# Attention on TensorE: turned-score banks filled ahead of score banks, the turned output and the small products between the two mask fills

### What does this kernel compute?

```python
# a0, on the layer-normed x: B, T, C = 16, 256, 128; H = 16 heads, D = 8
scores = jnp.einsum('bhtd,bhsd->bhts', q, k) * D ** (-0.5) + bias[None]   # bias: ALiBi and causal mask
attn = jax.nn.softmax(scores, axis=-1)
out = jnp.einsum('bhts,bhsd->bhtd', attn, v)
x = x + jnp.einsum('btc,dc->btd', out.transpose(0, 2, 1, 3).reshape(B, T, C), Wo)
# a1: the same with biases in the projections, no ALiBi, and
#     mask = (j <= i) & (j >= i - 32)
```

### What does the change do?

Three things move in TensorE's order. In each half step the mask of the turned scores is filled ahead of that of the scores, and the ring hands out its three buffers in that order (this decides which reader each fill waits for). The small products of a step are issued in the next step, between its first two mask fills. The wait for the readers of `misc` and the turned output move from behind the first half's products to between the two mask fills of the second half, so the first values product now comes ahead of them. No product is added, left out or resized, and the orders of the other engines stay.

```diff
--- before.py
+++ after.py
@@ -190,7 +190,7 @@
         slot_of, held_before, held, fills = {}, {}, {}, 0
         for s in steps:
             for half in range(2):
-                for kind, u in (("s", s), ("t", s - LEAD)):
+                for kind, u in (("t", s - LEAD), ("s", s)):
                     if has(u):
                         slot = slot_of[kind, u, half] = fills % SLOTS
                         if slot in held:
@@ -495,22 +495,32 @@
                 pe.matmul(misc[:, 0:SEQ], wq[:, :], xt[:, :], start=True, stop=True)
                 pe.matmul(misc[:, SEQ:2 * SEQ], wk[:, :], xt[:, :], start=True, stop=True).then_inc(qk_done, 1)
 
-            def fill(s, half):
-
-
-                u, w = s, s - LEAD
+            def mask_scores(u, half):
+
                 if has(u):
                     s_ps = ring[slot_of["s", u, half]]
                     freed("s", u, half)
                     for j in range(2):
                         pe.matmul(s_ps[:, j, cfg.s_at + cfg.mask_at:cfg.s_at + cfg.mask_at + cfg.mask_width], ident_bf[:, :], mask_s[:, :],
                                   start=True, stop=False, skip_group_check=True)
+
+            def mask_turned(w, half):
+
                 if has(w):
                     t_ps = ring[slot_of["t", w, half]]
                     freed("t", w, half)
                     for j in range(2):
                         pe.matmul(t_ps[:, j, cfg.t_at:cfg.t_at + cfg.mask_width], ident_bf[:, :], mask_t[:, :],
                                   start=True, stop=False, skip_group_check=True)
+
+            def products(s, half):
+
+
+                u, w = s, s - LEAD
+                if has(u):
+                    s_ps = ring[slot_of["s", u, half]]
+                if has(w):
+                    t_ps = ring[slot_of["t", w, half]]
                 for late in (1, 0):
                     if has(u):
                         b, g = u // GROUPS, u % GROUPS
@@ -575,17 +585,8 @@
                 if r % 4 == 3:
                     after(pe, qk_ready, batches(t + 3))
 
-            for s in steps:
+            def small_products(s):
                 t, w = s // 4, s - LEAD
-                fill(s, 0)
-                misc_read(s - 1)
-                if has(w - 2):
-                    turn_output(w - 2)
-                if has(w - 1):
-                    probs_values(w - 1, 0)
-                fill(s, 1)
-                if has(w - 1):
-                    probs_values(w - 1, 1)
                 if has(w - 2):
                     pe.wait_ge(attn_ready, w - 1)
                 if s % 4 == 0 and 0 <= t - 1 < BATCH:
@@ -600,6 +601,24 @@
                     turn_x(t + 2)
                 if s % 4 == 3 and 0 <= t + 2 < BATCH:
                     queries_keys(t + 2)
+
+            for s in steps:
+                w = s - LEAD
+                mask_turned(w, 0)
+                small_products(s - 1)
+                mask_scores(s, 0)
+                products(s, 0)
+                if has(w - 1):
+                    probs_values(w - 1, 0)
+                mask_turned(w, 1)
+                misc_read(s - 1)
+                if has(w - 2):
+                    turn_output(w - 2)
+                mask_scores(s, 1)
+                products(s, 1)
+                if has(w - 1):
+                    probs_values(w - 1, 1)
+            small_products(steps[-1])
```

### What does the profiler show before the change?

The page is one execution under the profiler, slowest core; times in us unless marked ns, Lnnn a source line. Parts: engine busy times, 40 slices in busy tenths (PEclk is TensorE's granted clock), DMA queues, the critical chain, the costliest instruction groups (busy, mean ns, idle before and its releaser), DMA issues. The chain is left out here.

```text
span 1457.5 us, 29041 instructions
## 1 busy us (share of the span) xinstructions
PE 1174.0 (81%) x10121; PEld 855.0 (59%) x10121; DVE 775.8 (53%) x2238; ACT 660.0 (45%) x1396; POOL 517.7 (36%) x672
## 2 busy tenths in 40 slices
PE   3999999976899999974999969999999411099991
PEld 2555555535688878754888835555554311099990
DVE  3566656524566666543566445555553313067773
ACT  2466666544555555521433325555555311065550
POOL 3422233005555555413333033223310155735551
PEclk9999999997899999996999959999999555599996
DMA  4543234202455445516920034322330011122216
GB/s 145 196 157 122 105 132 141 82 2 103 167 169 171 170 160 171 169 58 208 335 87 1 1 123 145 113 103 104 124 128 7 3 33 34 49 74 75 74 56 184
DMA packets 96927, 163.31 MB, mean 112 GB/s; under 512 B 10616, under 2 KB 69184, under 8 KB 90320
## 3 DMA queue, kind: packets, MB, share of 16 engines
q1 hardware_dynamic: 86608, 141.60, 29.0%
q0 software_dynamic: 8672, 19.07, 4.2%
q10 hardware_dynamic: 1504, 0.79, 0.2%
HBM read 81.88 MB, written 79.00 MB: 110 GB/s over the span
## 5 line engine op out<-in xcount | busy, mean ns | idle before, releaser
L384 DVE TENSOR_REDUCE a_seg_max<-a_ring 128x6 f32<-128x768 f32 (+1 forms) x256 | 219.6, 858 | 196.2 <-PE a_ring L521 196.2
L328 ACT ACTIVATE a_probs<-a_ring 128x768 f32<-128x768 f32 (+1 forms) x256 | 186.5, 729 | 191.4 <-PE a_ring L531 191.4
L265 POOL TENSOR_TENSOR a_qk_rows<-a_qk,a_qk_rows 128x256 fp32r<-128x256 f32 x64 | 45.3, 728 | 340.3 <-ACT a_qk_rows L301 340.3
L521 PE MATMUL a_ring<-a_strips 31*128 31x256 f32 x1024 | 135.8, 344 | 4.6 <-DMA a_strips<-strip_scratch 4.6
L531 PE MATMUL a_ring<-a_strips 32*128 32x256 f32 x1024 | 129.3, 330 | 0.2 <-DMA a_strips<-a_neg_max_t 0.2
L551 PE MATMUL a_o_ps<-a_probs,a_v_aug 128*32 128x128 f32 (+2 forms) x2048 | 126.3, 319 | 0.0
L521 PEld LDWEIGHTS a_ring<-a_strips 31*128 31x128 f32 x1024 | 80.7, 194 | 67.2 <-issue 61.3
L506 PE MATMUL a_ring<-a_mask_s,ident_bf 128*128 128x256 bf16 (+1 forms) x512 | 108.5, 296 | 0.1
L512 PE MATMUL a_ring<-a_mask_t,ident_bf 128*128 128x256 bf16 (+1 forms) x512 | 102.8, 283 | 4.4 <-DVE a_seg_max L384 2.5
L1865 POOL DMA_INDIRECT returned<-ffn_y_rows,ffn_back_index x78 | 74.6, 957 | 82.0 <-DVE ffn_y_rows L2052 69.8
L893 POOL DMA_INDIRECT moa_q_pick<-query_rows,moa_q_index x64 | 63.4, 991 | 97.9 <-issue 89.4
(11 more groups left out here) (335 smaller groups left out, 3007.3 us busy)
## 6 DMA issues: line engine op xcount, KB each, us to landing
a_strips<-strip_scratch SPq DMA_DIRECT2D x32, 1024.0 KB, 4.8
strip_scratch<-a_qk_rows SPq DMA_DIRECT2D x96, 256.0 KB, 2.8
slots<-blank SPq DMA_DIRECT2D x8, 2210.0 KB, 20.6
query_rows<-moa_q_rows SPq DMA_DIRECT2D x32, 512.0 KB, 3.1
moa_masks<-mask_scratch SPq DMA_DIRECT2D x16, 1024.0 KB, 5.8
moa_band_in<-band_scratch SPq DMA_DIRECT2D x32, 192.0 KB, 3.0
ffn_slot_in<-slots SPq DMA_DIRECT2D x39, 130.0 KB, 2.2
band_scratch<-moa_band SPq DMA_DIRECT2D x16, 256.0 KB, 3.8
```

The source lines that it names most:

```text
L328: act.activation(probs[u % 2][:, lo:lo + 2, :], ring[slot_of["t", u, half]][:, :, cfg.t_at:cfg.t_at + W], ACT.Exp, scale=scale).then_inc(p ...
L384: dve.tensor_reduce(seg_max[:, lo:lo + 2, u % GROUPS, :], src, mybir.AxisListType.X, ALU.max, negate=True).then_inc(s_reduced, 1)
L521: mm = pe.matmul(s_ps[:, j, (1 - late) * SEQ:(2 - late) * SEQ], rows[:, 0, late * P:(late + 1) * P], rows[:, 1, :], start=False, stop=(lat ...
```

### How fast was the old version?

| | before |
|---|---|
| median of 3 runs | 1466.58 us (1463.94 to 1467.27) |
| profiled execution: its time, its span | 1459.29 us, 1457.5 us |
| TensorE busy | 1174.0 us (81%) |
| TensorE weight loads busy | 855.0 us (59%) |
| VectorE busy | 775.8 us (53%) |
| ScalarE busy | 660.0 us (45%) |
| 100 to 160 us (inside `a0`): TensorE, VectorE, ScalarE busy | 56.63, 35.86, 36.47 of 60 us |
| 940 to 1000 us (inside `a1`): the same | 56.83, 34.15, 32.38 of 60 us |
| granted TensorE clock in both stretches | 1.00 |

### Did it help?

The kernel needs nearly the same time, 0.46% less.

| | before | after |
|---|---|---|
| median of 20 runs | 1465.24 us (1459.50 to 1470.87) | 1458.72 us (1452.88 to 1465.48) |
| ratio | | 0.9954, 95% interval 0.9940 to 0.9968 |
| profiled execution: time, span | 1459.29, 1457.5 us | 1461.13, 1459.3 us |

The kernel got faster by about 6.5 us (0.46%); 1476 us and "slower" had been forecast. The two profiled executions do not show this gain, since the one of before is among the fastest of its kernel and the one of after among the slower ones of its own.

A forecast was written before the change was run, and what follows sets the result against it. The prediction took TensorE's own order to set the end in both attentions (busy 56 of 60 us). Waits won -30, late exponential +29, short waits +10 gave +9 us: 1476 us, between 1455 and 1492 us.

The forecast's parts named there:

- "slower": Sign forecast for the whole kernel: +9 us to 1476 us, chance 0.62 slower, against 0.24 faster and 0.14 within 0.2%.
- The mechanism of the loss: Queries-and-keys step, once per batch: second score mask waits for ScalarE's late exponential, half step ends 0.9 us later.
- the 29 us of the prediction: Total cost of the late exponential after queries and keys, about 29 us with 32 batches over both layers.
- the other side of the sum: TensorE's gain from shorter waits in both attentions: 30 us won at first, another 10 us of it taken back.
- 30 us as won from waits: TensorE: 30 of 53 us, from turned output waiting for ScalarE's misc copies (36) and turned mask for VectorE's maxima (17).
- 10 us as lost again to short waits for exponentials: Step after queries and keys: ScalarE late again through copies of maxima and attention, taking back 10 us.
- The two further waits for exponentials: Step after queries and keys: two more short waits on exponentials, 0.1 to 0.4 us.

### Why was the prediction wrong?

**The main cause of the measured outcome.** The kernel got 0.46% faster because one of the three parts, moving the turned output (and its wait for the readers of the shared PSUM bank) between the two mask fills of the second half, wins 2.1%, and the swapped ring order gives most of that back. With the turned output alone moved the kernel took 1431.79 us against 1463.36 us; with the ring order alone swapped 1480.68 us against 1464.84 us; with both moves and the old ring 1432.56 us, so that the swap on top of them costs 26 us. Moving the small products alone made the kernel slower (1474.43 us); beside the moved turned output it makes no difference that these runs can tell (1432.56 against 1431.79 us). That the sum came out a little faster, and not slower as forecast, is due, by the estimate below, to a part of the win that is no wait: in its new place the turned output makes a half step 0.15 us shorter (1.92 to 1.77 us).

**The mechanism of the loss was right, and so was its size.** The prediction said that the second score mask would wait for the exponential of the same step, that this exponential is late once per batch because ScalarE first makes four copies for queries and keys, and that this step would end 0.9 us later. The step went from 4.33 to 5.19 us, with a wait of 1.27 us at the mask. Putting two of those copies behind the exponential took the step to 4.01 us and the kernel from 1458.72 to 1429.47 us, so the late exponential is worth 29 us here. That this equals the 29 us of the prediction is chance in part: the prediction took 32 times the 0.9 us by which the step got longer than before (measured, 27 us), and this run took away the whole wait, 1.18 us a step, while some of its steps began to wait for a DMA. The Trainium skill, in the opening table of "TensorE: Matmul & The Clock Gate", lists ScalarE's queue as a strict FIFO; the trace agrees: the exponential, whose turned scores had been ready since about 95.0 us, started at 96.28 us, only at the end of two of the copies, which began at 95.23 us and took 1.15 us together.

**The step that failed was the other side of the sum: it had no term for the order of the matmuls itself.** The prediction booked 30 us as won from waits and 10 us as lost again to short waits for exponentials, 20 us in all, or 0.6 us for each of 32 batches, and took the time of the matmuls as fixed. The three steps without the long wait won 1.04 us per batch (4.46, 4.49 and 3.80 to 4.16, 4.00 and 3.55 us). With 0.86 us lost in the fourth that leaves 0.18 us per batch in the first attention and 0.21 us in the second.

**What the order is worth.** A half step that waits for nobody fell from 1.92 to 1.77 us with the same matmuls in it (in the second attention from 1.81 to 1.66 us); with the turned output alone put back in the changed kernel it took 1.92 and 1.81 us again. Before, the turned output (128x128 weights) was issued between products with 31x128 weights and values products with 128x32 weights; ahead of each of the 128 first values products the weight load sat idle for 0.17 us, 21.6 us in all, with no other engine behind it. In the other three kernels with the turned output in its old place (ring order swapped, small products moved, and both) this line reads 21.6, 19.6 and 24.0 us; wherever it stands between the masks, 1.2 to 1.5 us. So the place of the turned output makes the difference. Why it costs less there is not shown as firmly, since no run changed the shape of the weights alone. The Trainium skill, "TensorEngine Tiling (Array Packing)", Key Properties, says that changing the tiling mode, not just the tile, drains TensorE. The traces agree as far as they go: the idle times without a releaser stand at changes of the weights' shape, 0.17 us from 128x128 to 128x32, 0.41 us from 128x32 back to the masks after the long values product, 0.21 us from the masks to the products; from the products to the values product or the turned output it is 0.13 us, and between masks and turned output, all 128x128, 0.06 us or less where no exponential is waited for.

**Sum for a batch.** Where an exponential ends last, a shorter order only makes the wait for it longer: with the turned output put back, the queries-and-keys step kept its 5.18 us, while the turned-input step went from 3.55 to 3.69 us. So I count the order only in the two steps whose second half has no such wait, turned input and values with projection: 0.15 us in the second half of each, and in the latter 0.09 us more (1.88 to 1.79 us from values to the next products) through the moved small products. That makes 0.39 us of the 1.04 us. The other 0.65 us are shorter waits, beside the 0.6 us that had been forecast. With the waits alone a batch would have got 0.2 us longer, about 7 us over 32 batches, which is what had been forecast (9 us); with 0.39 us from the order it got 0.18 us shorter. The order turned the sign. This is an estimate from medians of the steps in two traces: no run has the waits of the changed kernel without its order, and the ends of each attention run with other steps.

**A smaller miss.** The two further waits for exponentials were put at 0.1 to 0.4 us. The step behind queries and keys waits about 0.6 us (2.38 us between products against 1.77 us without a wait): there ScalarE copies maxima and attention first. More was lost than forecast, so more must have been won too, and that the net of 0.65 us lies near the 0.6 us forecast is in part luck.

**In the old ring order the win is mostly the hidden wait.** There the moved turned output won 1.20 us per batch between a step's first and second products, summed over its four steps (8.74 to 7.54 us). The waits in these four stretches, for readers of the shared bank, had been 1.06 us (8.74 us less four times 1.92 us), and they went; the half without a wait went only from 1.92 to 1.88 us, as VectorE's maxima then end last (25.8 us of waits for them in all). In the new ring, where VectorE is far, the order shows in full.

**The parts do not simply add.** The three alone, 32 us won and 11 and 16 us lost, would sum to 5 us won, near the 6.5 us measured, but by chance: the small products alone cost 11 us and beside the moved turned output nothing, and the ring order alone cost 16 us and beside the two moves 26 us. Turned output and ring order without the small products were not run.

### What carries over to other kernels?

Price the order of matmuls on TensorE as well as its waits: look in the trace for idle weight loads with no releaser, see whether the weights' shape changes there, and try matmuls of one shape side by side. Count that gain only where no other engine ends last. When the order in which a ring of buffers is filled changes, list for each fill which reader it now waits for and how late that reader can be; a late reader one place away can cost most of its lateness in every round (0.86 us a batch here). Try the parts of a change by themselves: here one part held the whole win and another gave most of it back.

### What did the runs show of the hardware that was not expected?

The time of one kernel goes with the clock granted to it. Of the 20 runs of the changed kernel the seven with a mean granted clock of 0.902 to 0.906 took 1452.9 to 1457.1 us, and the 13 with 0.894 to 0.900 took 1457.5 to 1465.5 us. In the two traces the clock in the second attention rose from 1.2 to 2.4 GHz at 872.5 us before and only at 887.9 us after, and the first output of that attention was turned at 885.16 and 891.46 us. Over the whole span the changed kernel's profiled execution had 20 us more at 1.2 GHz (298 against 278 us; mean granted clock 0.898 against 0.905), which costs up to 10 us where TensorE is busy throughout, an estimate. That is enough to hide, in the profiled executions of 1459.29 and 1461.13 us, a gain that twenty runs show.

The changed kernel also waited three times, up to 1.1 us, for the DMA that brings the row maxima (2.8 us in all, in the profiled execution; 0.4 us before). Four of 13 steps with values and projection in the first attention were 0.2 to 1.3 us longer than the rest, 3.6 us in all, against one by 0.3 us before; the medians of the steps leave this out. Why that DMA came late was not tried.
